# Edge sums of a graph layer: 32-column one-hots in four column groups, then a placing product

**Profile.** The page is one execution under the profiler, slowest core; times in us unless marked ns, Lnnn a source line. Parts: engine busy times, 40 slices in busy tenths (PEclk is TensorE's granted clock), DMA queues, the critical chain, the costliest instruction groups (busy, mean ns, idle before and its releaser), DMA issues.

```text
span 1017.1 us, 17854 instructions
## 1 busy us (share of the span) xinstructions
PE 899.8 (88%) x5509; PEld 796.8 (78%) x5509; DVE 545.2 (54%) x1706; ACT 364.7 (36%) x920; POOL 434.6 (43%) x474
## 2 busy tenths in 40 slices
PE   1589888879999989989979869689999999999996
PEld 0266666776988977977978758579999999999995
DVE  6724444452555635535533796755655555555554
ACT  1512111113222212212211324245665576575663
POOL 3577777777777777777772631300000000000000
PEclk9999999678999979979979979569999999999998
DMA  7654444333333333333331220100000000000000
GB/s 180 195 170 132 141 136 120 104 106 104 107 105 103 103 104 102 103 106 102 106 104 37 83 63 12 31 1 2 1 26 0 20 6 0 25 0 0 25 0 25
DMA packets 39392, 73.47 MB, mean 72 GB/s; under 512 B 8188, under 2 KB 24732, under 8 KB 39361
## 3 DMA queue, kind: packets, MB, share of 16 engines
q0 software_dynamic: 18816, 51.41, 17.1%
q1 hardware_dynamic: 17375, 18.20, 6.2%
q10 hardware_dynamic: 3170, 3.48, 1.2%
HBM read 63.46 MB, written 6.40 MB: 69 GB/s over the span
## 4 chain that ended last, share of the span: by engine, by line
PE 50%; POOL 22%; issue 13%; DVE 9%; DMA 2%; ACT 2%; SPq 1%; POOLq 0%; DVEq 0%; ACTq 0%
POOL ring L528 22%; PE ps_big L742 13%; PE ps_row L742 9%; PE ps_agg L742 7%; PE ps_big L702 7%; PE ps_agg L612 6%; PE ps_tr L742 2%; PE ps_row L765 2%; PE ps_row L711 1%; PE ps_big L669 1%; DMA ring<-xn_rows,src_g 1%; ACT el_e L991 1%; DVE resid L1270 1%; PE ps_row L689 1%; DVE st_all L1022 1%
## 5 line engine op out<-in xcount | busy, mean ns | idle before, releaser
L528 POOL DMA_INDIRECT ring<-xn_rows,src_g x392 | 379.8, 969 | 126.8 <-issue 121.9
L612 PEld LDWEIGHTS ps_agg<-ring 128*128 128x128 f32 x1568 | 207.3, 210 | 49.9 <-issue 35.7
L612 PE MATMUL ps_agg<-ring 128*128 128x64 f32 x1568 | 208.7, 291 | 32.9 <-DMA ring<-xn_rows,src_g 32.8
L988 ACT ACTIVATE hidden_hl<-ps_big,eb_sb 128x376 fp32r<-128x376 f32 x120 | 69.2, 577 | 118.2 <-PE ps_big L742 118.2
L1069 DVE TENSOR_SCALAR ring<-win_iota,rel_g,w_g 128x64 f32<-128x64 f32 x404 | 101.6, 335 | 0.7
L742 PE MATMUL ps_row<-ew_hl,hidden_hl 128*125 128x256 f32 x480 | 88.5, 282 | 1.0 <-DVE resid L1346 1.0
L742 PEld LDWEIGHTS ps_row<-ew_hl,hidden_hl 128*125 128x125 f32 x480 | 73.0, 185 | 3.0 <-DVE resid L1346 3.0
L742 PE MATMUL ps_big<-hidden_hl,ew_hl 128*128 128x376 f32 x360 | 69.2, 341 | 5.4 <-DVE hidden_hl L1333 5.4
L1348 DVE SCALAR_TENSOR_TENSOR resid<-ps_row,gates_g,resid 125x256 f32 x120 | 57.9, 483 | 23.5 <-PE ps_row L742 23.4
L991 ACT ACTIVATE el_e<-ps_big,eb_sb 128x376 f32<-128x376 f32 x120 | 68.2, 568 | 0.0
L637 PE MATMUL ps_big<-mix_w,cols 128*125 128x512 f32 x100 | 54.4, 671 | 15.5 <-DMA cols<-arena 15.5
(11 more groups left out here) (202 smaller groups left out, 1592.6 us busy)
## 6 DMA issues: line engine op xcount, KB each, us to landing
ring<-xn_rows,src_g POOLq DMA_INDIRECT x392, 2.7
raw<-in_ew SPq DMA_DIRECT2D x18, 256.0 KB, 2.6
cols<-arena SPq DMA_DIRECT2D x5, 625.0 KB, 4.3
resid<-in_x SPq DMA_DIRECT2D x5, 560.0 KB
out_rows<-resid SPq DMA_DIRECT2D x5, 375.0 KB
xn_rows<-cols SPq DMA_DIRECT2D x3, 560.0 KB
out_rows<-resid SPq DMA_DIRECT2D x5, 250.0 KB
xn_rows<-rows SPq DMA_DIRECT2D x2, 560.0 KB
```

The source lines that it names most:

```text
L528: nc.gpsimd.indirect_dma_start(out=msg[:, c, :], out_offset=None, in_=xn_dram[:, :], in_offset=bass.IndirectOffsetOnAxis(ap=src_g[:, half ...
L612: last = nc.tensor.matmul(ps_agg[:, q % 2, k * WIN:(k + 1) * WIN], msg[:, place * QC + c, k * 128:(k + 1) * 128], onehot[:, place * QC + c ...
L988: nc.scalar.activation(hi[:, m, at:at + width], bank, ACT.Relu, bias=bias)
```

**Timings so far.**

- time, median of 3 runs: 1018.41 us (1018.24 to 1018.75)
- the profiled execution's own time: 1019.14 us
- its span in the trace: 1017.1 us
- TensorE busy (PE): 899.8 us, 88%
- VectorE busy (DVE): 545.2 us, 54%
- ScalarE busy (ACT): 364.7 us, 36%
- GpSimd busy (POOL): 434.6 us, 43%
- first and last gather start (L528): 41.0 and 540.5 us
- mean granted clock of TensorE: 0.927 of full

**Computes.**

```python
xn = layernorm(x)
msgs = edge_w[:, None] * xn[edge_src]                                # 50000 x 256
x_neigh = jax.ops.segment_sum(msgs, edge_dst, num_segments=3125)     # what the change acts on
out = xn @ w_self.T + x_neigh @ w_neigh.T                            # then scaled to unit rows
x = x + out / norm(out) + linear_attention_block(xn)
x = x + mixture_of_six_experts(layernorm(x))
```

**Change tried.** In a first step each chunk of 128 edges gets a one-hot of only 32 columns, relative to the chunk's own first destination, and it is the weight; the 256 columns of the messages are streamed. The four chunks of a quad write to the four groups of 32 PSUM partitions, so that one bank holds 4 x 32 sums of 256 features. ScalarE copies them to SBUF (`sums`). In a second step two products with `sums` as weights and an unweighted one-hot of 64 columns (`spread_hot`, one per quad, built by VectorE) place the sums in the quad's window; VectorE adds the result to `accT` as before. The placing of a quad comes one step after its sums, and its addition two steps after. In the head, VectorE and TensorE also work out the chunks' first destinations and their offsets in the window. A memset of `gate_pad` moves from the head to behind the loops, the loading of expert weights starts two phase counts later, and a copy behind the loops is dropped.

```diff
 def agg(first, qpg, g, q):                                   # TensorE
-    pe.wait_ge(s_add, g * qpg + (first + max(q - 1, 0) + 1))
+    pe.wait_ge(s_part, done + (q + 1))
     pe.wait_ge(s_msg[place], ...)
-    for k in range(KC):
-        for c in range(QC):
-            last = nc.tensor.matmul(ps_agg[:, q % 2, k * WIN:(k + 1) * WIN],
-                                    msg[:, place * QC + c, k * 128:(k + 1) * 128],
-                                    onehot[:, place * QC + c, :], start=(c == 0), stop=(c == QC - 1))
-    last.then_inc(s_quad, 1)
+    for c in range(QC):
+        last = nc.tensor.matmul(ps_agg[HOT * c:HOT * (c + 1), 0, 0:D], onehot[:, place * QC + c, :],
+                                msg[:, place * QC + c, :], start=True, stop=True)
+    last.then_inc(s_quad, 1)
+    if q:
+        put(first, qpg, g, q - 1)
+
+def put(first, qpg, g, q):
+    done = g * qpg + first
+    pe.wait_ge(s_part, done + (q + 2))
+    pe.wait_ge(s_add, done + (q + 1))
+    for k in range(KC):
+        last = nc.tensor.matmul(ps_agg[:, 1, k * WIN:(k + 1) * WIN], sums[:, k * 128:(k + 1) * 128],
+                                spread_hot[:, q % RQ, :], start=True, stop=True)
+    last.then_inc(s_placed, 1)
...
+def gather_sums(first, qpg, g, q):                           # ScalarE, at every step G
+    act.wait_ge(s_quad, g * qpg + (first + q + RQ + 1))
+    act.wait_ge(s_placed, g * qpg + (first + q + 1))
+    nc.scalar.copy(sums[:, :], ps_agg[:, 0, 0:D]).then_inc(s_part, 1)
...
 def build(place, c0):                                        # VectorE
     for c in range(QC):
-        last = nc.vector.tensor_scalar(onehot[:, place * QC + c, :], win_iota[:, :], rel_g..., w_g..., ALU.is_equal, ALU.mult)
-    last.then_inc(s_hot, 1)
+        nc.vector.tensor_scalar(onehot[:, place * QC + c, :], win_iota[:, 0:HOT], rel_g..., w_g..., ALU.is_equal, ALU.mult)
+    nc.vector.tensor_scalar(spread_hot[:, place, :], win_iota[:, :], off_g[:, c0 // QC:c0 // QC + 1], None,
+                            ALU.is_equal).then_inc(s_hot, 1)
 def quad(first, qpg, g, q):
     if q < qpg:
         dve.wait_ge(s_quad, g * qpg + (first + q + AHEAD + 1))
+        if first + q + AHEAD >= RQ:
+            dve.wait_ge(s_placed, g * qpg + (first + q + AHEAD - RQ + 2))
         build((q + AHEAD) % RQ, q * QC)
-    # then the addition of quad q - 1
+    # then the addition of quad q - 2; behind the last step those of the last two
...
 # VectorE in the head, before the statistics of x
-p.add(nc.vector.tensor_reduce(out=low_f[:, :], in_=dst_f, op=ALU.min, axis=AX))
-p.link(nc.vector.tensor_reduce(out=span_f[:, :], in_=dst_f, op=ALU.max, axis=AX))
-nc.vector.tensor_tensor(out=span_f[:, :], in0=span_f[:, :], in1=low_f[:, :], op=ALU.subtract)
-nc.vector.tensor_scalar(dst_f, dst_f, low_f[:, 0:1], None, ALU.subtract)
+p.add(nc.vector.tensor_reduce(out=low_c[:, :], in_=by_chunk, op=ALU.min, axis=AX))
+p.link(nc.vector.tensor_reduce(out=span_c[:, :], in_=by_chunk, op=ALU.max, axis=AX))
+p.link(nc.vector.tensor_reduce(out=low_f[:, :], in_=low_c[:, :], op=ALU.min, axis=AX))
+p.link(nc.vector.tensor_scalar(lim_f[:, :], low_f[:, :], float(WIN - HOT), None, ALU.add))
+p.link(nc.vector.tensor_scalar(low_c[:, :], low_c[:, :], lim_f[:, 0:1], None, ALU.min))
+p.link(nc.vector.tensor_tensor(out=span_c[:, :], in0=span_c[:, :], in1=low_c[:, :], op=ALU.subtract))
+p.add(nc.vector.tensor_reduce(out=span_f[:, :], in_=span_c[:, :], op=ALU.max, axis=AX))
+p.link(nc.vector.tensor_scalar(off_c[:, :, :], low_c..., low_f[:, 0:1], None, ALU.subtract))
+nc.vector.tensor_tensor(out=by_chunk, in0=by_chunk, in1=low_c..., op=ALU.subtract)
+nc.vector.tensor_scalar(place_i[:, :], place_i[:, :], HOT - 1, None, ALU.bitwise_and)
+nc.vector.tensor_copy(place_f[:, :], place_i[:, :])
```

More of the change, by code:

```diff
@@ L89, in gps_layer_kernel @@
     WIN = 64
+    HOT = 32
     ER = 128
@@ L213, in gps_layer_kernel @@
         raw = sb("raw", [128, RAW, KC, D])
+        off_c = raw[0:NQ, 0, 0, 0:QC * HOT].rearrange("p (c n) -> p c n", c=QC)
+        low_all = raw[0:1, 1, :, :].rearrange("p c n -> p (c n)")[:, 0:NCH]
         rb1_sb = sb("rb1_sb", [128, 1])
@@ L231, in gps_layer_kernel @@
         low_f = sb("low_f", [NQ, 1])
+        lim_f = sb("lim_f", [NQ, 1])
+        low_c = sb("low_c", [NQ, QC])
+        span_c = sb("span_c", [NQ, QC])
+        place_i = sb("place_i", [128, 1], I32)
+        place_f = sb("place_f", [128, 1])
+        off_all = sb("off_all", [128, NQ + AHEAD])
+        off_g = sb("off_g", [128, QMAX])
         span_f = sb("span_f", [NQ, 1])
@@ L239, in gps_layer_kernel @@
         src_g = sb("src_g", [ER, 2 * RING], I32)
-        ring, ring_at = region("ring", max(RING * (D + WIN), 2 * XW))
+        ring, ring_at = region("ring", max(RING * (D + HOT) + RQ * WIN, 2 * XW))
         msg = ring[0:ER, 0:RING * D].rearrange("p (c n) -> p c n", c=RING)
-        onehot = ring[0:ER, RING * D:RING * (D + WIN)].rearrange("p (c n) -> p c n", c=RING)
+        onehot = ring[0:ER, RING * D:RING * (D + HOT)].rearrange("p (c n) -> p c n", c=RING)
+        spread_hot = ring[:, RING * (D + HOT):RING * (D + HOT) + RQ * WIN].rearrange("p (c n) -> p c n", c=RQ)
         cols_sb, cols_at = region("cols", (4 * KC + H1) * GN)
@@ L267, in gps_layer_kernel @@
         rowC = row_tiles(2)
-        low_all = rows_sb[0:1, 0:NCH]
         vg_sb, values_at = region("values", TG * KC * 129)
@@ L278, in gps_layer_kernel @@
         gate_pad = sb("gate_pad", [ER, TG, 128])
+        sums = gate_pad[:, 1:1 + KC, :].rearrange("p a n -> p (a n)")
         win_iota_i = gate_pad[:, 0, 0:WIN].bitcast(I32)
@@ L306, in gps_layer_kernel @@
         s_edge_tr = sem("s_edge_tr")
-        s_low_all = sem("s_low_all")
         s_low_in, s_low_tr, s_span = sem("s_low_in"), sem("s_low_tr"), sem("s_span")
@@ L328, in gps_layer_kernel @@
         s_add = sem("s_add")
+        s_part, s_placed = sem("s_part"), sem("s_placed")
+        s_off_tr, s_off = sem("s_off_tr"), sem("s_off")
+        s_place = sem("s_place")
         s_v1 = sem("s_v1")
@@ L465, in _ @@
                 sp.dma_start(t, w).then_inc(s_wffn, 16)
-            sp.wait_ge(s_phase, 3)
+            sp.wait_ge(s_phase, 5)
             for k, w in enumerate((ew1, ew2, ew3)):
@@ L491, in _ @@
             nc.gpsimd.iota(win_iota_i, pattern=[[1, WIN]], base=0, channel_multiplier=0).then_inc(s_ident, 1)
+            nc.gpsimd.iota(place_i[:, :], pattern=[[1, 1]], base=0, channel_multiplier=1).then_inc(s_place, 1)
             nc.gpsimd.memset(b3_sb[:, :], 0.0).then_inc(s_ident, 1)
@@ L541, in _ @@
             pool.wait_ge(s_phase, 3)
-            with pool.If(pool.value_load(spill_i[0:1, 0:1], min_val=0, max_val=N) > WIN - 1):
+            with pool.If(pool.value_load(spill_i[0:1, 0:1], min_val=0, max_val=N) > HOT - 1):
                 with pool.Fori(0, NCH) as c:
@@ L574, in _ @@
             pe.sem_inc(s_quad, RQ)
+            pe.sem_inc(s_placed, 1)
             for started in (s_kvp, s_kv_mm, s_big_mm, s_xn_tr):
@@ L590, in _ @@
             last.then_inc(s_low_tr, 1)
+            last = nc.tensor.matmul(ps_tr[:, 0:NQ], off_c[:, :, :].rearrange("p c n -> p (c n)"), ident[0:NQ, 0:NQ],
+                                    start=True, stop=True)
+            for c in range(QC):
+                last = nc.tensor.matmul(ps_tr[0:1, (1 + c) * NQ:(2 + c) * NQ], low_c[:, c:c + 1], ident[0:NQ, 0:NQ],
+                                        start=True, stop=True)
+            last.then_inc(s_off_tr, 1)
             pe.wait_ge(s_edges, 48)
@@ L603, in agg @@
             def agg(first, qpg, g, q):
-                place = q % RQ
-                pe.wait_ge(s_hot, g * qpg + (first + q + 1))
-                pe.wait_ge(s_add, g * qpg + (first + max(q - 1, 0) + 1))
+                place, done = q % RQ, g * qpg + first
+                pe.wait_ge(s_hot, done + (q + 1))
+                pe.wait_ge(s_part, done + (q + 1))
                 pe.wait_ge(s_msg[place], 16 * QC * (qpg // RQ) * g + 16 * QC * ((first + q) // RQ + 1))
-                for k in range(KC):
-                    for c in range(QC):
-                        last = nc.tensor.matmul(ps_agg[:, q % 2, k * WIN:(k + 1) * WIN],
-                                                msg[:, place * QC + c, k * 128:(k + 1) * 128],
-                                                onehot[:, place * QC + c, :], start=(c == 0), stop=(c == QC - 1))
-                last.then_inc(s_quad, 1)
+                for c in range(QC):
+                    last = nc.tensor.matmul(ps_agg[HOT * c:HOT * (c + 1), 0, 0:D], onehot[:, place * QC + c, :],
[7 more added lines that the diff above has]
+                pe.wait_ge(s_add, done + (q + 1))
+                for k in range(KC):
+                    last = nc.tensor.matmul(ps_agg[:, 1, k * WIN:(k + 1) * WIN], sums[:, k * 128:(k + 1) * 128],
+                                            spread_hot[:, q % RQ, :], start=True, stop=True)
+                last.then_inc(s_placed, 1)
             pe.wait_ge(s_wkv, 32)
@@ L643, in _ @@
```

(76 more changed lines are left out.)

**Outcome.** Change in run time: +2.6%.

The changed kernel takes 1043.64 us (1041.46 to 1048.52, four runs) against 1018.39 us before: 1.0256 times the time, 95% interval 1.0233 to 1.0279, so 25 us slower. Its profiled run took 1045.56 us, 2 us more than the median.

The account below looks back on a forecast made before the run. GpSimd's gathers, some 500 us in all, were taken to set the pace; about +2 us in the head and -2.4 us less about 1 us at the end nearly cancel, loops may add a few: 1021 us, 8 in 10 from 1012 to 1034.

Parts of the forecast that it names:

- The gathers set the pace before, so TensorE's saving is worth little: Loops: GpSimd's 392 gathers, about 1.28 us each, some 500 us, set the pace; work taken from TensorE is mostly off the path.
- The four column groups overlap and save about 0.8 us a quad: TensorE's sums per quad: 0.5 us if the groups run together, plus 0.45 us placing, against some 1.8 us before.
- Placing waits for the addition of the same step, about 1 us in nine of fifteen quads: Loop passes: TensorE stands about 1 us longer in about nine of fifteen quads, for VectorE's addition behind its other work.
- may add a few us where TensorE's lag fills the five-quad ring: Loop passes: a few us might be added where TensorE falls behind the gathers and fills their five-quad ring.
- may fall further: Loops: TensorE's granted clock, already below full there, may drop further when TensorE stands longer; no size given.
- Head about +2 us, end about -1.4 us: Before the first gather, VectorE's small operations add about 2 us; behind the last gathers, -2.4 us less about 1 us.
- The rival with 1012 us: Loops: overlapped column groups keep TensorE ahead and a lighter VectorE quickens gathers, 1012 us; chance 0.22 of over 0.2% faster.

**Why the prediction was wrong.**

It forecast 1021 us and at most 1034; it was 1043.64. That the kernel would become slower, and by which wait, was right; that the gathers would go on setting the pace of the loops was wrong, since two terms of TensorE's side were mis-sized.

**The gathers set the pace before, so TensorE's saving is worth little: right.** With half of the products left out of the kernel before, TensorE was busy 43 us less in the four passes and they took 298.2 us as ever; the whole gained 4 us.

**The four column groups overlap and save about 0.8 us a quad: right, with 0.7.** Eight instructions of 256 columns take 0.64 us in the four groups; eight of 256 columns with full-width weights take 1.89 us one after another, 3.0 times as long. With 0.5 us for the placing, a quad that waits for nothing takes 1.1 us and not 1.8. The Trainium skill, "TensorEngine Tiling (Array Packing)", section Theoretical Speedup, gives up to 4 times for 32 columns; the trace agrees with the kind and shows 3.0.

**Placing waits for the addition of the same step, about 1 us in nine of fifteen quads: right in kind, too small.** It was 1.6 us each, 60.4 us in 38 stalls within the passes, where 36 stalls of 1 us had been forecast. The prediction read VectorE's end against the end of the old sums. The new sums end some 1.25 us sooner (0.64 against 1.89 us), but VectorE does not: it starts from a row product ahead of the sums and ends 2.1 us after their start. Nor did one-hots of half the columns shorten what stands ahead of the addition: four of them took 0.90 us where they had taken 0.96, and a fifth of 0.25 us was added. The Trainium skill, "TensorEngine Tiling (Array Packing)", section PSUM Bottleneck, says: "Tiling speeds up TensorE but not PSUM evacuation". The trace agrees in part: the wait ends with the addition that takes the results out of PSUM, but the addition is 0.28 of the 2.1 us, and most of the rest is other work that VectorE does first.

**The loops "may add a few us where TensorE's lag fills the five-quad ring": this is the step that failed.** They added 26 us, as TensorE and not the gathers became their pace. By the prediction's own prices TensorE's side of the four passes would even have become 12 us shorter: 60 quads shorter by 0.8 us, 48 us, against 36 us of stalls. The runs showed a wait of 60.4 us in place of 36, and TensorE only 23.3 us less busy in place of 48. The sums and their placing did take 42 us less, but the rest of TensorE's work in the passes, the same instructions, took 15 us more (203.8 against 188.8 us), at a mean granted clock of 0.90 against 0.92: the prediction said that the clock "may fall further" and put no price on it. With 5 us of small waits that is 42 us more for TensorE, and it had only 16.8 us of waiting for gathers to spare; the other 25 us lengthened the passes.

How the 26 us divide is seen where the sums were issued three times in the stalled quads: the steps were as long as before, but the granted clock was 0.95, the untouched products took 187.8 us, and the passes were 16 us shorter. About 10 us of the 26 remained there. So some 16 us of the loss came with the lower clock that TensorE was granted when it stood more; no run changed the clock alone.

**Head about +2 us, end about -1.4 us: right for the head, half for the end.** The first gather started 1.8 us later (42.8 against 41.0 us), behind VectorE's added small operations, and the stretch from the last pass to the projection was 0.7 us shorter. The rival with 1012 us also counted on a lighter VectorE; VectorE was busy 558.9 us against 545.2.

The main cause of the 25 us is thus shown: the placing products wait for an addition that VectorE does in the same step behind its statistics and one-hots, and sums of 0.64 us no longer cover that work. With one step more slack for the placing, and the same work, the kernel took 1021.73 us; with VectorE's addition put ahead of its one-hots, 1020.49 us; the kernel before beside them took 1017.64. The wait alone, put into the kernel before, changed nothing (0.9965 to 1.0004 of its time): its 1.9 us sums cover most of the work, TensorE stood 19.3 us in place of 60.4, and about 13 us of that came out of its wait for gathers. So it takes both. Of the 3 to 4 us by which the two mended kernels remain behind the kernel before, 1.6 us are the later first gather (42.6 us); where the rest lies is not shown.

**What to carry to other kernels.**

Before making a product shorter, look at what runs beside it: if another engine needs 2 us in the same step and the next product waits for it, a product of 1.9 us hides that work and one of 0.6 us only exposes it. When a stage is split in two, let each half consume what was finished a step earlier (another buffer), or put the operation that the other engine waits for first in its own list. And add up every stall against the slack that the pacing engine leaves, pass by pass (here 60.4 us of stalls against 16.8 us of slack), with a price for a lower granted clock: here 15 us on products that nobody had touched.

**What the runs showed of the hardware.**

More TensorE work made a kernel faster: with 31 us of repeated products in the stalled quads the time fell from 1043.64 to 1031.45 us. The granted clock in the passes rose from 0.90 to 0.95, and TensorE stood 0.75 us a quad in place of 1.6. At the lower level, 1.2 GHz, the same eight products took 3.53 us that took 1.89 us at 2.4 GHz; in the changed kernel that stretch (granted clock 0.51) came behind seven quads in a row with stalls of 1.6 to 2.1 us each, but an earlier one in the same pass (337.8 to 341.6 us, 0.55) came at the first of these stalls, so the rows give no rule. And the clock alone told little of the time: two kernels with 0.87 in the passes (the placing a step later, and the halved products) ran them at the gathers' pace, because TensorE was not the pace there.

Halving a one-hot's columns from 64 to 32 took 335 ns to 320 ns on VectorE: at these two sizes the width hardly counts.
